# SyncE's queue at a layer boundary: the last quarter of the next layer's weights in front of the shift rows and v rows

## What was changed

In the last slot of a layer, the wait for `w_lo_out[0]` and the transfer of the next layer's fourth weight part are issued before the slot's shift rows and v rows. Before, they were issued behind them. Nothing else is changed.

```diff
@@ def layer(l, first=False, last=False), in SyncE's program
                         sp.wait_ge(ffn_stored, (l + 1) * BATCH - 1)
                         for c in W_PARTS[:3]:
                             load_qkv(l + 1, c)
+                    if k == tiles - 1 and not last:
+
+                        sp.wait_ge(w_lo_out[0], l + 2)
+                        load_qkv(l + 1, 3)
                     if t == 3 and not (first and k < NT):
                         shift_rows(l * BATCH + k // NT - 1)
 
@@
                     sp.dma_start(v_odd[WIN:P, t, :], v_even[0:P - WIN, t, :]).then_inc(v_moved[t], 16)
                     if t:
                         sp.dma_start(v_odd[0:WIN, t, :], v_even[P - WIN:P, t - 1, :]).then_inc(v_moved[t], 16)
-                    if k == tiles - 1 and not last:
-
-                        sp.wait_ge(w_lo_out[0], l + 2)
-                        load_qkv(l + 1, 3)
                     if k == 2 and not first:
```

## The program it belongs to

```python
def shift_tokens(t):
    a, s = jnp.split(t, 2, -1)
    s = jnp.pad(s, ((0, 0), (1, 0), (0, 0)))[:, :-1]
    return jnp.concatenate([a, s], -1)

def attn_layer(x, Wqkv, qs, ksc, Wo):
    qkv = x @ Wqkv                       # 128 -> 3 x 1024, 16 heads of 64
    q, k, v = jnp.split(qkv, 3, -1)
    q = l2norm(q) * qs; k = l2norm(k) * ksc
    ...                                  # rotary tables on q and k
    out = local_attention(q, k, v)       # windows of 32, each looks one window back
    return out @ Wo

def ffn_layer(x, g, bln, W1, b1, W2, b2):
    xn = (x - mu) / jnp.sqrt(var + 1e-05) * g + bln
    a, gate = jnp.split(xn @ W1 + b1, 2, -1)
    return a * jax.nn.gelu(gate, approximate=False) @ W2 + b2

for i in range(6):
    x = attn_layer(shift_tokens(x), Wqkv[i], q_scale[i], k_scale[i], Wo[i]) + x
    x = ffn_layer(shift_tokens(x), ln_g[i], ln_b[i], W1[i], b1[i], W2[i], b2[i]) + x
```

## Where the time went without the edit

| | before |
|---|---|
| median of 3 executions | 1999.15 us (1996.63 to 2002.39) |
| profiled execution, its own time | 2001.61 us |
| its span | 1999.8 us |
| granted TensorE clock, mean | 0.963 |
| PE (TensorE) busy | 1836.1 us, 92% |
| DVE (VectorE) busy | 1741.4 us, 87% |
| ACT (ScalarE) busy | 1644.0 us, 82% |
| POOL (GpSimd) busy | 1078.0 us, 54% |
| idle of ACT at L1130 (`wqkv_hi`) until a transfer `gelu<-in_wqkv` had landed | 17.1 us, 5 times |
| `gelu<-in_wqkv`, from issue to landing, 256 KB | median 3.3 us |

### One profiled run, no edit

One profiled execution on the slowest core, in us unless ns is written; L12 is line 12 of the kernel. 1 busy time (PEld: TensorE's weight loads), 2 busy tenths in 40 slices (PEclk: granted clock), 3 DMA queues, 4 the chain that ended last, 5 costly groups with the idle time before them and its releaser, 6 DMA issues.

```text
span 1999.8 us, 56741 instructions
## 1 busy us (share of the span) xinstructions
PE 1836.1 (92%) x21376; PEld 1412.4 (71%) x21376; DVE 1741.4 (87%) x3113; ACT 1644.0 (82%) x3063; POOL 1078.0 (54%) x653
## 2 busy tenths in 40 slices
PE   5899886799989999999999899999999998999993
PEld 3455443577778777777787688777877886788772
DVE  5777765999989999999999899999999998999963
ACT  4676665789988998899889888998899898888970
POOL 3633212566575555665555665656555666565631
PEclk7899988999999999999999999999999999999997
DMA  2000001111211111211111111112111111111110
GB/s 81 2 2 2 12 23 45 36 36 36 65 43 47 48 38 39 67 36 49 51 36 62 43 50 40 43 39 63 32 57 45 45 52 41 49 51 32 44 36 24
DMA packets 38564, 81.99 MB, mean 41 GB/s; under 512 B 6936, under 2 KB 17472, under 8 KB 38336
## 3 DMA queue, kind: packets, MB, share of 16 engines
q1 hardware_dynamic: 38336, 78.75, 13.3%
HBM read 20.08 MB, written 2.10 MB: 11 GB/s over the span
## 4 chain that ended last, share of the span: by engine, by line
PE 48%; issue 10%; DVE 10%; ACT 10%; DMA 1%; SPq 1%; DVEq 0%; ACTq 0%; POOL 0%; POOLq 0%
PE ffn_ps L1634 8%; PE score_ps L1620 7%; PE turn_ps L1603 5%; PE turn_ps L1578 5%; PE proj_ps L1563 5%; PE proj_ps L1564 4%; PE proj_ps L1565 4%; PE ffn_ps L1661 3%; PE turn_ps L1587 3%; PE ffn_ps L1667 3%; ACT q_diag L1211 2%; DVE turned L874 2%; DVE probs L899 1%; DVE ready L889 1%; ACT L1292 1%
## 5 line engine op out<-in xcount | busy, mean ns | idle before, releaser
L563 POOL TENSOR_TENSOR unit<-unit,table 128x1024 f32<-128x1024 f32 x192 | 510.0, 2676 | 416.8 <-ACT squares L1177 254.8
L568 POOL TENSOR_TENSOR probs<-probs,rrow 128x512 f32<-128x512 f32 x192 | 365.0, 1901 | 210.0 <-DVE rrow L910 209.9
L1563 PE MATMUL proj_ps<-wqkv_hi,shift_lo 128*128 128x512 f32 x576 | 305.0, 530 | 18.0 <-ACT unit L1170 11.5
L889 DVE TENSOR_TENSOR ready<-turned,rnorm 128x1024 f32<-128x1024 f32 x192 | 249.4, 1318 | 38.5 <-PE turn_ps L1578 34.0
L1578 PE MATMUL turn_ps<-ident,ready 128*128 128x128 f32 x1536 | 228.7, 277 | 48.0 <-ACT q_diag L1211 41.7
L1578 PEld LDWEIGHTS turn_ps<-ident,ready 128*128 128x128 f32 x1536 | 184.5, 143 | 105.7 <-issue 76.3
L1170 ACT ACTIVATE unit<-proj_ps 128x512 f32<-128x512 f32 x384 | 230.7, 602 | 15.2 <-PE proj_ps L1565 9.4
L1226 ACT ACTIVATE probsT<-turn_ps 64x512 f32<-64x512 f32 x384 | 227.4, 592 | 12.7 <-PE turn_ps L1587 8.1
L880 DVE TENSOR_TENSOR turned<-turned,unit 128x1024 f32<-128x1024 f32 x192 | 233.3, 1216 | 2.1 <-POOL unit L563 2.1
L839 DVE TENSOR_REDUCE ssq_pair<-squares 128x16 f32<-128x1024 f32 x192 | 231.7, 1207 | 2.6 <-ACT squares L1177 2.6
L1620 PEld LDWEIGHTS score_ps<-kT,q_diag 128*64 128x64 f32 x6144 | 195.4, 138 | 52.8 <-issue 52.8
(11 more groups left out here) (148 smaller groups left out, 3947.0 us busy)
## 6 DMA issues: line engine op xcount, KB each, us to landing
v_odd<-v_even SPq DMA_DIRECT2D x96, 384.0 KB, 3.5
v_odd<-v_even SPq DMA_DIRECT2D x72, 128.0 KB, 3.4
xcur<-XB SPq DMA_DIRECT2D x23, 256.0 KB, 3.6
gelu<-in_wqkv SPq DMA_DIRECT2D x14, 256.0 KB, 3.3
wo_s<-in_wo SPq DMA_DIRECT2D x6, 512.0 KB, 3.7
gelu<-in_wqkv SPq DMA_DIRECT2D x6, 512.0 KB, 3.8
mid<-mid SPq DMA_DIRECT2D x24, 112.0 KB, 2.1
w_s<-in_w SPq DMA_DIRECT2D x6, 384.0 KB, 3.9
```

The costliest lines, as they stand in the source:

```text
L563: pool.tensor_tensor(qk_rows(s, j), qk_rows(s, j), heads(row, H), ALU.mult).then_inc(own_out, 1)
L568: pool.tensor_tensor(probs[:, j], probs[:, j], each(rrow[:, j], 2 * WIN), ALU.mult).then_inc(probs_out, 1)
L889: dve.tensor_tensor(ready[:, j], turned[:, j], each(rnorm[:, s % 2, j * H:(j + 1) * H], DH), ALU.mult).then_inc(rotary_out, 1)
L1563: pe.matmul(there, shift_lo[:, tile], high, start=True, stop=False)
```

## On the chip

Faster: a run takes 0.66% less time than it did.

| | before | after |
|---|---|---|
| median | 1998.35 us (6 executions, 1996.63 to 2002.39) | 1984.82 us (6 executions, 1983.09 to 1988.48) |
| ratio | | 0.9934, 95% interval 0.992 to 0.9948 |
| profiled execution, its span | 1999.8 us | 1986.7 us |

The kernel became 13.5 us faster, 0.66%. First the page after: its span, its busy times (engine, us, share of the span, instructions) and the shares of the chain that ended last.

A forecast was written before the change was run, and what follows sets the result against it. The prediction took TensorE's v projection, held by GpSimd's rstd and low part, as the bound. Between 2.1 and 3.3 us a boundary, say 2.6, times five is 13 us: 1999 - 13 = 1986 us, range 1980 to 1994.

The forecast's parts named there:

- the wait and how the change removes it: At five layer boundaries ScalarE waits for the last weights, 17.1 us in all; moved ahead, the transfer delays nothing beyond its issue.
- The step that failed: At each boundary GpSimd's rstd, then the first v quarter's low part, hold TensorE's v projection until near 580.1: 2.1 us gained.
- a term for the projection: At each boundary TensorE's v projection starts near 580.1 instead of 582.20, 2.1 us gained.
- one for the clock: TensorE's half-clock stretch costs another 1.1 us at boundaries where it outlasts the v projection.
- the first half of the reason: At the first boundary the transfer lands by about 571.5, ScalarE copies the weights 3.3 us earlier, TensorE restarts near 576.
- The feared case: TensorE's new 2.6 us stop before v projection drops the clock, 1.3 us a boundary: 1995 us; chance of "the same" 0.10.

## Looking back

### Why the prediction was right, and where one of its steps was not

**What was seen rightly: the wait and how the change removes it.** The prediction said that ScalarE sits more than 3 us at each of the five layer boundaries for the last quarter of the weights, because SyncE issues that transfer behind shift rows that wait for VectorE's sum. It said that moving it to the front costs those rows nothing, because what it waits for, GpSimd's low part of the q weights, ends earlier than the sum. Both hold: ScalarE's 17.1 us of waits for it in all are gone, and the shift rows are issued 0.71 us behind the sum, as before. The place of the transfer is what makes the gain: with it put back between the shift rows and the v rows, ScalarE waited 1.8 to 2.0 us at each boundary and the gain fell from 13.5 to 5.9 us.

**The main cause of the gain.** Times here are counted from VectorE's sum at a boundary (the operation that frees the shift rows), and a boundary's stretch lasts from that sum to the next sequence's. ScalarE copies the weights 3.4 to 3.6 us earlier and then q; TensorE makes its transposes of `ready` earlier, and VectorE, which stood still 2.6 to 2.7 us for its second product with the norms (`ready`), no longer does. So VectorE starts the next rotation (its products with the rotary tables) 12.3 us behind its sum instead of 14.9 to 15.2 us. From the start of the rotation to the next sum it is 56.0 us (56.01 to 56.07) at 32 of the 40 boundaries in eight profiles, with either order of the transfer and with other changes beside it; at the other eight, in all of which the granted clock fell, it is 56.9 to 58.3 us. The gain per boundary is therefore the shift of the rotation: 2.7 to 2.9 us at four boundaries, and 1.74 us at the first, together 12.99 us of the profile's 13.1 us.

**What kept the rest of ScalarE's 3.4 to 3.6 us.** With the weights there in time, TensorE's transposes are done 6.8 us behind the sum, but VectorE is busy with its first `ready` until 8.15 us and can't start the second one sooner. The idle time that it had in front of it before is used up. The second `ready` starts 2.7 to 2.8 us earlier than before; 0.3 to 0.5 us of this belongs to the old half clock, at which the four transposes that VectorE waits for took 0.90 to 1.09 us instead of 0.63.

**A loss that is none.** VectorE's normalised rows, four operations, take 3.04 us after and 2.08 us before (at the second boundary), and `ready` went the other way, from 2.27 to 1.22 us. Both come from GpSimd's two low parts of v, each of which lengthens one operation of VectorE by 1 us: before the second `ready` (1.22 to 2.27) and the first normalised row (0.34 to 1.31), after the first two normalised rows (1.29 and 1.32). From the start of the second `ready` to the rotation it is 4.1 to 4.2 us in either order. In each of these pairs the operation that started second is the one that takes longer: before, a low part that started 0.1 us ahead of `ready` took 1.29 us and that `ready` 2.27 us; the next low part, started 1.15 us behind that `ready`, took 2.27 us itself. The Trainium skill, "GPSIMD Engine Reference", section "1. Specifications", says that GpSimd shares its SBUF interfaces with VectorE and that they contend when VectorE's instruction has two SBUF inputs or runs in a two-port mode. The trace agrees for `ready`, a product of two inputs: low parts started behind it take up to 2.32 us instead of 1.28.

**The step that failed: what sets how much is kept.** The prediction said that GpSimd's rstd, and behind it the low part of the first v quarter, would hold up TensorE's v projection, that this kept 2.1 us a boundary, and that 1.1 us came on top where the old half-clock stretch had reached beyond that projection. The stop was there, as forecast, 2.13 us long (forecast 2.6) and ended by GpSimd's low part. But it doesn't set the length. With the low part ahead of rstd the projection started 1.16 us earlier and TensorE's second v projection 0.18 us earlier, TensorE kept its full clock at all five boundaries, and the stretch was 1.07 us longer, by the delay of VectorE's rotation. The old half clock did cost time, but in another place and less than the 1.1 us that the sum charged where it applied: it was the 0.3 to 0.5 us a boundary of the transposes. The time of the kernel before with TensorE kept busy by extra transposes can't show this by itself, 2000.65 us against 1999.19 us, ratio 1.0005 (0.9987 to 1.0024), as its transfers landed later and made ScalarE wait 3.0 us longer in all. The forecast 2.6 us a boundary, 13 us in all, met 12.99 us by luck: a term for the projection that doesn't count, and one for the clock, added up to nearly what VectorE's row gave. Only the first half of the reason was right.

**The feared case came, in part.** The prediction named as the strongest way to the other side that the new stop lowers TensorE's clock, at 1.3 us each time, down to 1995 us. In three profiles of the new order without filling (one of them with rstd left out, which moved nothing else) the granted clock fell to 0.50, the lower of its two levels (1.2 and 2.4 GHz), at 1, 2 and 4 of the five boundaries. There the stretch lasted 69.2 to 70.6 us instead of 68.3, so 0.9 to 2.3 us are given back, because TensorE now comes later to what VectorE waits for: in the first profile VectorE waited 2.08 us for TensorE's products ahead of the gated product (`gelu`) at the boundary with the half clock, and 1.43 us at the next one at full clock. With both stops filled by extra transposes the clock stayed up at all five, the stretches were 68.30 to 68.35 us, and the kernel took 1984.91 us; the unfilled one beside it took 1987.85 us, too close to its spread to be separated by timing. So the feared case costs some microseconds in an execution, not the gain. The Trainium skill, "TensorE: Matmul & The Clock Gate", section "What's actually happening", says that the same kernel sees a differing number of slow matmuls from run to run, and the trace agrees: the same stops, 1.26 and 2.13 us, were followed by the half clock at some boundaries and not at others.

**What the forecast could have read.** The trace of before showed VectorE idle 2.59 us for `ready` and then busy without a gap up to the rotation. Its row was as good a candidate for the limit as TensorE's, and that idle time, 2.6 to 2.7 us a boundary and some 13 us in all, is about what its row could give back.

### What to carry to other kernels

When a wait is removed, follow the shift along each engine's row to the next point where the stretch always has the same length behind it, and take the engine whose row reaches that point last; a new stop on the busiest engine is not by itself the limit. To find that point, align two traces on an instruction that recurs once per iteration: here one operation of VectorE gave the length of a boundary to 0.05 us, where the timing of the whole kernel has a spread of several us. A half-clock stretch costs what another engine waits for in it: here 0.3 to 0.5 us of transposes in the old order, not the whole slowdown. When a filling experiment is used to price it, compare stretches and the waits in them, since the filled kernel can be later elsewhere and the total then hides the effect.

### What the runs showed of the hardware that was not expected

Beside `ready`, a VectorE product of 128x1024 with two inputs, operations of GpSimd that started behind it made almost no headway until it was over, whatever their size. The 128x4 power (rstd) takes 1.95 us at the 23 places where it starts 0.14 us behind a `ready`, and 1.01 or 1.02 us at the other 17 in the kernel before. A product of 128x1 put in its place took 1.14 us, against a median of 0.19 us elsewhere. GpSimd's subtraction of 128x512, started 0.83 us earlier behind the second `ready`, ended at the same moment, 10.5 us behind the sum. So leaving out a short operation of GpSimd in such a place gains next to nothing. The other way round a low part holds up VectorE: its second `ready` or a normalised row, where it started behind one, took 1 us longer.

With 36 extra transposes on TensorE in the old order, the 256 KB transfer of the weights, issued at the same distance from the sum within 0.1 us (0.5 us later at the third boundary), landed later from boundary to boundary: ScalarE waited 3.39, 3.57, 3.99, 4.21 and 4.93 us. The DMA view of the last boundary in that kernel (a queue's packets, MB and share; then size and median us to landing):

```profile
q8 instruction: 1, 0.02, 0.7%
...
gelu<-in_wqkv SPq DMA_DIRECT2D x1, 256.0 KB, 4.8
```

and in the kernel before, over the same stretch of time, where no instruction packet stands:

```profile
gelu<-in_wqkv SPq DMA_DIRECT2D x1, 256.0 KB, 3.3
```

But such an instruction packet stands beside the transfer at the second boundary of the longer kernel too, and there it landed in 3.1 us, as in the kernel before. Whether the fetching of TensorE's longer program delays the transfer was not tried and stays open.
